# Causal attention with row maxima: 12 key differences per pass in place of 14, and a new order of the pass

## The chip, the cores and the metric

The kernel runs on one core of one Trainium2 chip. The metric is device time in microseconds. The engines are TensorE (PE, matmuls; PEld, its weight loads), VectorE (DVE), ScalarE (ACT), GpSimd (POOL) and SyncE (SP), which issues the DMAs.

## The reference

One transformer layer on x of 4 x 2048 x 256: a layer norm, causal attention with 16 heads of 16 dimensions, and a feed-forward branch with ternary weights, both added to x. What matters here is the attention:

```python
q_lat = (x @ Wq_down).reshape(b, t, H, L)
...
q = jnp.concatenate([q_c, _apply_rope(q_e, cos, sin)], axis=-1)
k = jnp.concatenate([k_c, _apply_rope(k_e, cos, sin)], axis=-1)
scores = jnp.einsum('bhqd,bhkd->bhqk', q, k) * scale
scores = jnp.where(causal[None, None], scores, -jnp.inf)
att = jax.nn.softmax(scores, axis=-1)
y = jnp.einsum('bhqk,bhkd->bhqd', att, v)
y = y.transpose(0, 2, 1, 3).reshape(b, t, c)
return y @ Wc
```

## The kernel before

A first stage makes Q, K and V and the feed-forward branch, and stores them in HBM. The attention stage follows, and only this one is touched. It works in 16 passes (`quad` in the code), each for 4 heads of one batch entry. A pass sees the 2048 positions as 4 query tiles (c = 0 to 3) of 512 and 16 rows of 128 (t = 0 to 15).

The softmax needs the maximum of each row before the Exp. So each pass computes its scores twice. First with the queries along the partitions, into three PSUM banks `sm`, where VectorE takes the maxima ("fills" or "entries", list `SEQ`). Then with the keys along the partitions, into two PSUM banks `st` of 1024 columns, where ScalarE takes the Exp into `prob` ("units"); these scores already carry the row maxima as extra rows of Q. From `prob` TensorE makes the weighted sums of V in one bank `pv` (36 steps), which ScalarE copies to `Y` (line 1335) when a query tile is done, 4 times in a pass.

The entries of `SEQ` have roles, each with a line of VectorE's:
- "plain" (line 1438): the maximum of 512 scores of one head, one row block t and one block k of 512 keys, read from a bank.
- "edge" (line 1421): a block on the diagonal, with a mask added.
- "paired" (line 1433): the maxima of key blocks 0 and 1 at once. TensorE multiplies the queries with the difference of the two key blocks (`DK`, line 1542, two heads in one `st` bank), ScalarE takes its positive part into one of three buffers `excess` (line 1345, Relu), and VectorE adds that to the scores of block 0 and takes the maximum, in an instruction and a reading of its accumulator. `by_difference` says for which query tile c, head pair hp and row t this is done. Elsewhere blocks 0 and 1 are two plain entries.
- "rows" (lines 1527, 1381, 1383): the maxima of one of three groups of query tiles (tiles 0 and 1, tile 2, tile 3) are transposed on TensorE and split by VectorE in two halves `mh` and `ml`, which SP loads into Q with eight DMAs (line 1101). The first scores of the group's first tile wait for them.
- "project" (lines 1503 and 1399): a piece of the output projection of an earlier batch entry, at the places `PROJECT_AT`.

TensorE takes all this in one order, written out by hand as the string `TIMETABLE`, which each pass but the last plays from start to end: m is the next entry, x the next difference, s the next unit of scores, w the next step of weighted sums. Entries and differences run ahead of the scores: a pass begins at entry 58 (`AHEAD`) and plays the first 58 entries of the next pass; the first `XAHEAD` differences are likewise those of the next pass. The last pass plays the same string without what belongs to a next pass (`LAST`), with projections put in. The fill of a bank waits for VectorE to have read the fill three before, a unit or difference for ScalarE to have read the one two before:

```python
pe.wait_ge(sm_read, quad * NE + e + 1)
dst = sm[(slot * NE + e) % SM]
...
pe.wait_ge(exp_done, quad * UNITS_RUN + number + 1)
```

VectorE takes the entries and ScalarE the units and differences in the order of the same string. Two matmuls on different halves of the array's rows (heads g = 0 and 1 of a pair) can stream side by side, so the string's order also sets how often they do.

Of the kernel before, what the change touches and what calls it, by code (L numbers as in the profile page):

```python
# [765 lines left out]
GROUP_OF = {c: n for n, cs in enumerate(GROUPS) for c in cs}  # L766
LATE = 4
LEAD = 7
PROJECT_AT = (64, 75, 87, 99)
EXCESSES = 3  # L770
ROWS_LOADED = 16 * 2 * G

# [4 lines left out]

def by_difference(c, hp, t):

    return c == 3 or c == 2 and (hp == 0 or t % 2 == 1)  # L780


def maxima_sequence():


    sequence = []
    for n, cs in enumerate(GROUPS):
        blocks = []
        for t in range(SUB * cs[0], SUB * (cs[-1] + 1)):
            c, place = divmod(t, SUB)  # L790
            for hp in range(G // 2):
                pair = by_difference(c, hp, t)
                for k in range(c):
                    if pair and k == 1:
                        continue
                    role = "paired" if pair and k == 0 else "plain"
                    blocks += [(role, ((2 * hp + g, t, k, 0),)) for g in range(2)]
            pairs = range(G // 2)
            if place == 1:
                blocks += [("edge", tuple((2 * hp + g, t, c, hp * 2 * P) for hp in pairs)) for g in range(2)]  # L800
            elif place == 2:
                blocks += [("edge", ((2 * hp + g, t - 2, c, 0), (2 * hp + g, t, c, P))) for hp in pairs for g in range(2)]
            elif place == 3:
                blocks += [("edge", ((2 * hp + g, t, c, 0),)) for hp in pairs for g in range(2)]
        last = blocks[-1]
        sequence += blocks[:LATE] + [("rows", (n - 1) % NG)] + blocks[LATE:-1] + [last + ("ends", n)]
    for s in reversed(range(SUB)):
        sequence.insert(PROJECT_AT[s], ("project", s))
    return sequence
# [29 lines left out]
def score_units():  # L839
# [25 lines left out]


TIMETABLE = (
    "wsmmswxmmwmsmsmmsmmswmmsmxwxmmsmwmxmsmmsmmsmwsmmsmwsmmsmwmxmxmmsmmxw"
    "msmsmwsmmmxmswsmmsmsmmsmwmsmsmwmmsmswsmmmswxmmswsmmsmwsmmsmwsmsmmxwm"
    "smmswmsmmswsmmmswxmwmssmmwsmsmmmswsmmswsmmmswsmmswsmmmswsmmswsmsmmms"  # L870
    "wxmmmswsmmswmsmmxwmsmmswxmmms"
)


# [829 lines left out]
```

## Time and profile before

| what | value |
|---|---|
| median of 3 runs | 1908.34 us (1906.18 to 1909.17) |
| the profiled execution | 1908.34 us, span 1906.5 us |
| mean granted TensorE clock | 0.978 |
| attention stage | from about 500 us to the end |
| a pass | about 82.4 us |

A row of a view of instructions gives a line, an engine, an operation, what it writes and reads, its count, its busy time and its mean, and the idle time of the engine just before it. In the view in order of time a row begins with its start and its length in us.

### The profile page before, as it was taken

Reading aid. Unit: us, or ns where it says so; the run is one execution under the profiler, and the core shown is the slowest. Engines: PE = TensorE matmul, PEld = TensorE weight load, DVE = VectorE, ACT = ScalarE, POOL = GpSimd, SP = SyncE. Lnnn points to the kernel's source line nnn. Section 1 sums busy time; section 2 is a strip of 40 time slices with the busy share of each in tenths; the row PEclk is TensorE's granted clock in tenths of the full one; section 3 lists DMA queues with packets and bytes.
Section 4 is the critical chain, followed back from the end, with each engine's and each line's share of the span. In section 5 each row is a group of like instructions: output and inputs, shape, how many; then the busy total and the mean of one; then the engine's idle time right before and its main releaser. Section 6 shows DMA issues by size and latency. Waiting matters only on the chain.

```text
span 1906.5 us, 41847 instructions
## 1 busy us (share of the span) xinstructions
PE 1830.2 (96%) x13879; PEld 697.9 (37%) x13879; DVE 1679.5 (88%) x4770; ACT 1583.0 (83%) x1916; POOL 539.6 (28%) x648
## 2 busy tenths in 40 slices
PE   6799999999889999999999999999999999999998
PEld 6455655655512222222332323223232322323223
DVE  5699999999789999999999999999999999999961
ACT  2476676667339999999999999999999999999994
POOL 0121122112161332415234141432414144241220
PEclk8899999999959999999999999999999999999999
DMA  4033233335344043141423314152341415324112
GB/s 177 26 97 105 78 97 105 85 90 119 92 99 64 18 64 53 27 64 22 85 38 74 58 44 64 43 95 36 66 64 39 71 37 94 46 57 64 36 43 71
DMA packets 160324, 129.01 MB, mean 68 GB/s; under 512 B 95344, under 2 KB 144752, under 8 KB 159768
## 3 DMA queue, kind: packets, MB, share of 16 engines
q1 hardware_dynamic: 160152, 126.88, 30.9%
q8 instruction: 89, 1.46, 0.3%
q14 instruction: 83, 0.68, 0.1%
HBM read 74.60 MB, written 42.98 MB: 62 GB/s over the span
## 4 chain that ended last, share of the span: by engine, by line
PE 45%; ACT 10%; issue 7%; DVE 5%; DMA 3%; SPq 2%; POOL 1%; DVEq 0%; ACTq 0%; POOLq 0%
PE pv L1570 18%; PE st L1555 11%; PE sm L1532 10%; ACT prob L1352 8%; PE sm L1503 3%; PE st L1542 2%; DVE sm L1433 2%; DMA scratch_i<-inverse 2%; ACT excess L1345 1%; DVE sm L1421 1%; SPq L953 1%; DVE pm L1438 1%; DVE pm L1421 1%; DVE pm L1433 1%; PE sm L1527 0%
## 5 line engine op out<-in xcount | busy, mean ns | idle before, releaser
L1352 ACT ACTIVATE prob<-st 128x1024 f32<-128x1024 f32 x1088 | 1047.6, 1028 | 52.7 <-PE st L1555 43.6
L1570 PE MATMUL pv<-prob,V 128*32 128x512 f32 (+3 forms) x5120 | 587.1, 540 | 0.3 <-ACT Y L1335 0.2
L1421 DVE CUSTOM_DVE_ANT_0 sm<-sm,mask 128x256 f32<-128x256 f32 (+3 forms) x1024 | 474.1, 521 | 32.4 <-PE sm L1532 28.2
L1532 PE MATMUL sm<-K,Q 48*128 48x512 f16 (+3 forms) x2112 | 477.9, 348 | 16.8 <-DVE pm L1421 7.1
L1555 PE MATMUL st<-Q,K 50*128 50x512 f16 (+3 forms) x2560 | 475.4, 352 | 13.5 <-ACT prob L1352 8.4
L1438 DVE TENSOR_REDUCE pm<-sm 128x1 f32<-128x512 f32 x640 | 412.8, 684 | 38.8 <-PE sm L1532 35.2
L1311 POOL TENSOR_SCALAR_AFFINE_SELECT prob<-prob 128x256 f32<-128x256 f32 (+1 forms) x448 | 191.5, 441 | 865.3 <-ACT prob L1352 855.8
L1433 DVE CUSTOM_DVE_ANT_0 sm<-sm,excess 128x512 f32<-128x512 f32 x448 | 301.5, 712 | 15.6 <-PE sm L1532 14.7
L1532 PEld LDWEIGHTS sm<-K,Q 48*128 48x128 f16 x2112 | 151.4, 94 | 325.1 <-DVE pm L1433 109.6
L1555 PEld LDWEIGHTS st<-Q,K 50*128 50x128 f16 x2560 | 125.0, 93 | 369.2 <-ACT prob L1352 269.8
L1345 ACT ACTIVATE excess<-st 128x1024 f32<-128x1024 f32 x218 | 220.3, 1025 | 8.7 <-DVE pm L1438 5.1
L1570 PEld LDWEIGHTS pv<-prob,V 128*32 128x32 f32 x5120 | 107.4, 108 | 174.5 <-issue 153.4
L1421 DVE DVE_READ_ACCUMULATOR2_ANT pm<- 128x1 f32 x1024 | 145.0, 142 | 0.2
L653 ACT ACTIVATE g<-bank 128x512 f32<-128x512 f32 x128 | 76.7, 599 | 56.1 <-PE bank L727 56.1
L688 PE MATMUL bank<-wWP,gh 128*128 128x256 f16 x512 | 113.6, 273 | 0.0
L688 PE MATMUL bank<-wWP,gl 128*128 128x256 f16 x512 | 113.5, 273 | 0.0
L1542 PE MATMUL st<-DK,Q 48*128 48x512 f16 x448 | 97.9, 389 | 5.5 <-POOL DK L1264 4.2
L538 DVE SCALAR_TENSOR_TENSOR gl<-g,wlnw,gh 128x512 f16<-128x512 f32 x128 | 92.2, 759 | 9.4 <-ACT gh L656 9.4
L473 POOL TENSOR_TENSOR frs<-fve,wmhalf 128x4 f32<-128x4 f32 x16 | 16.3, 1018 | 283.3 <-DVE fve L610 283.3
L656 ACT ACTIVATE gh<-g,wlnw 128x512 f16<-128x512 f32 x128 | 93.6, 731 | 0.0
L658 ACT ACTIVATE g<-g 128x512 f32<-128x512 f32 x128 | 81.5, 636 | 0.0
L727 PE MATMUL bank<-xh,wWF 128*128 128x512 f16 x256 | 78.6, 389 | 1.5 <-DVE xl L532 1.5
(169 smaller groups left out, 1944.7 us busy)
## 6 DMA issues: line engine op xcount, KB each, us to landing
Q<-scratch_q SPq DMA_DIRECT2D x102, 128.0 KB, 4.5
K<-scratch_k SPq DMA_DIRECT2D x102, 128.0 KB, 7.2
x<-in_x SPq DMA_DIRECT2D x16, 512.0 KB, 4.5
scratch_v<-Rt SPq DMA_DIRECT2D x64, 128.0 KB, 2.0
scratch_r<-Rt SPq DMA_DIRECT2D x16, 512.0 KB, 3.2
V_raw<-scratch_v SPq DMA_DIRECT2D x16, 512.0 KB, 10.3
Yc<-Y SPq DMA_DIRECT2D x124, 64.0 KB
spread<-scratch_i SPq DMA_DIRECT2D x124, 64.0 KB, 2.3
```

Of the source, the lines that this page charges most:

```text
L656: act.activation(gh[:, hc - 1, :], g[:, hc - 1, 0, :], ACT.Copy, scale=w["lnw"][:, hc - 1:hc])\
L688: pe.matmul(bank[s][:, 0:C], lhsT=x[:, hc, s * P:(s + 1) * P], rhs=w["WP"][:, hc, :], start=hc + k == 0, stop=hc + k == HC)
L1311: pool.affine_select(out=x, in_=x, compare_op=ALU.is_ge, fill=0.0, base=0, pattern=[[0, count], [1, P]], channel_multiplier=-1).then_inc(m ...
L1345: act.activation(excess[((slot + ahead) % SLOTS * NX + k) % EXCESSES][:, :, :], st[number % ST][:, :, :], ACT.Relu)\
L1352: act.activation(prob_of(quad, k)[:, :, :], st[number % ST][:, :, :], ACT.Exp).then_inc(exp_done, 1)
L1421: i = dve.tensor_tensor_reduce(x, x, mask[:, CH - block_width(t, k):], 1.0, -3e38, ALU.add, ALU.max, best(h, t, k))
L1433: dve.tensor_tensor_reduce(bank[:, :], bank[:, :], excess[(slot * NX + r) % EXCESSES][:, h % 2, :], 1.0, -3e38, ALU.add, ALU.max, best(h, ...
L1438: dve.tensor_reduce(out=best(h, t, k), in_=bank[:, :], axis=AX.X, op=ALU.max).then_inc(sm_read, 1)
L1532: i = pe.matmul(dst[:, at:at + width], lhsT=Q[slot][r, h // 2, t * P:(t + 1) * P], rhs=K[slot][r, h // 2, k * CH:k * CH + width], start=Tr ...
L1542: i = pe.matmul(st[number % ST][:, g, :], lhsT=Q[slot][rows[g], h // 2, t * P:(t + 1) * P], rhs=DK[slot][rows[g], h // 2, :], start=True, ...
L1555: i = pe.matmul(st[number % ST][:, a, at:at + width], lhsT=K[slot][r, hp, j * P:(j + 1) * P], rhs=Q[slot][r, hp, (c + 1) * CH - width:(c + ...
L1570: i = pe.matmul(pv[2 * DH * h:2 * DH * (h + 1), CH - width:CH], lhsT=V[quad % VSLOTS][:, j, h, :], rhs=prob_of(quad, u)[:, h % 2, at:at + ...
```

## The change

`by_difference` no longer takes the second head pair (hp = 1) of query tile 2 at t = 9 and t = 11. So two differences fall away, with their two matmuls on `DK` and one Relu each; four paired entries become eight plain ones. A pass has 119 entries in place of 115, and 12 differences in place of 14; `XAHEAD` falls from 6 to 4. The second projection piece moves by two entries, and the string is another one. It now holds 119 m, 12 x, 68 s and 36 w; before it held 115, 14, 68 and 36.

```diff
-PROJECT_AT = (64, 75, 87, 99)
+PROJECT_AT = (64, 77, 87, 99)
...
 def by_difference(c, hp, t):
 
-    return c == 3 or c == 2 and (hp == 0 or t % 2 == 1)
+    return c == 3 or c == 2 and hp == 0
...
 TIMETABLE = (
-    "wsmmswxmmwmsmsmmsmmswmmsmxwxmmsmwmxmsmmsmmsmwsmmsmwsmmsmwmxmxmmsmmxw"
-    "msmsmwsmmmxmswsmmsmsmmsmwmsmsmwmmsmswsmmmswxmmswsmmsmwsmmsmwsmsmmxwm"
-    "smmswmsmmswsmmmswxmwmssmmwsmsmmmswsmmswsmmmswsmmswsmmmswsmmswsmsmmms"
-    "wxmmmswsmmswmsmmxwmsmmswxmmms"
+    "mwmxmmswsmmxmxmmsmwmmssmwmmsmswsmmwsmsmmmxmmsmsmwxmmsmwxmmsmsmsmmmsw"
+    "smmsmwsmsmmwsmmxmmmsmxwmsmwsmsmmwsmmmswxmmsmwsmmswmsmmxwsmsmmsmwsmms"
+    "wmsmmxwmsmmswmmsmswmsmmwmssmwmmsmswmsmsmwsmmsmwmmssmwmsmmswsmmsmwmsm"
+    "smwmsmmswmsmmmswmsmmswmsmxmwmsms"
 )
```

In VectorE's order, at row t = 11 of query tile 2 (the bank and buffer numbers are those of the second pass), four maxima with a difference stood ahead of a projection piece (line 1396 is its stand-in in the first passes). Before:

```order
L1433 ISA sm2,pm<-sm2,excess2 128x512
L1433 ISA pm 128x1
L1433 ISA sm0,pm<-sm0,excess2 128x512
L1433 ISA pm 128x1
L1433 ISA sm1,pm<-sm1,excess0 128x512
L1433 ISA pm 128x1
L1433 ISA sm2,pm<-sm2,excess0 128x512
L1433 ISA pm 128x1
L1396 COPY idle<-sm0 128x1
```

Now two of them are left, and four plain maxima stand behind the piece:

```order
L1433 ISA sm0,pm<-sm0,excess0 128x512
L1433 ISA pm 128x1
L1433 ISA sm1,pm<-sm1,excess0 128x512
L1433 ISA pm 128x1
L1396 COPY idle<-sm2 128x1
L1438 TENSOR_REDUCE pm<-sm0 128x1
L1438 TENSOR_REDUCE pm<-sm1 128x1
L1438 TENSOR_REDUCE pm<-sm2 128x1
L1438 TENSOR_REDUCE pm<-sm0 128x1
```

In ScalarE's order, the rows from the copy of Y that closes query tile 2 over the one that closes tile 3 to the one that closes tile 0 of the next pass (a count behind x tells how many stand in a row). Before:

```order
L1335 ACTIVATE Y<-pv 128x512
L1352 ACTIVATE prob<-st 128x1024 x18
L1345 ACTIVATE excess<-st 128x1024
L1352 ACTIVATE prob<-st 128x1024 x4
L1345 ACTIVATE excess<-st 128x1024
L1352 ACTIVATE prob<-st 128x1024 x2
L1345 ACTIVATE excess<-st 128x1024
L1352 ACTIVATE prob<-st 128x1024 x3
L1345 ACTIVATE excess<-st 128x1024
L1335 ACTIVATE Y<-pv 128x512
L1352 ACTIVATE prob<-st 128x1024 x5
L1345 ACTIVATE excess<-st 128x1024 x2
```

Now:

```order
L1335 ACTIVATE Y<-pv 128x512
L1352 ACTIVATE prob<-st 128x1024 x23
L1345 ACTIVATE excess<-st 128x1024
L1352 ACTIVATE prob<-st 128x1024 x2
L1345 ACTIVATE excess<-st 128x1024
L1352 ACTIVATE prob<-st 128x1024 x2
L1345 ACTIVATE excess<-st 128x1024 x2
L1352 ACTIVATE prob<-st 128x1024
L1335 ACTIVATE Y<-pv 128x512
L1352 ACTIVATE prob<-st 128x1024 x5
L1335 ACTIVATE Y<-pv 128x512
```

In this part of the pass the Relus have moved to its end, and none stands between the last two copies, where before there were two.

In TensorE's order, the end of the stretch from the transposed row maxima of the last group to the first scores of query tile 3 (the last unit of tile 2 is the row 128x256 x4, so the next row of L1555 is that first one). Before:

```order
L1532 MATMUL sm<-K,Q 128x512 x2
L1542 MATMUL st<-DK,Q 128x512 x2
L1570 MATMUL pv<-prob,V 32x512 x4
L1532 MATMUL sm<-K,Q 128x512
L1555 MATMUL st<-Q,K 128x384
L1555 MATMUL st<-Q,K 128x128
L1555 MATMUL st<-Q,K 128x384
L1555 MATMUL st<-Q,K 128x128
L1532 MATMUL sm<-K,Q 128x512 x2
L1555 MATMUL st<-Q,K 128x256 x4
L1570 MATMUL pv<-prob,V 32x512 x4
L1532 MATMUL sm<-K,Q 128x512
```

Now:

```order
L1532 MATMUL sm<-K,Q 128x512 x2
L1542 MATMUL st<-DK,Q 128x512 x2
L1570 MATMUL pv<-prob,V 32x512 x4
L1532 MATMUL sm<-K,Q 128x512
L1555 MATMUL st<-Q,K 128x256 x4
L1532 MATMUL sm<-K,Q 128x512 x2
L1555 MATMUL st<-Q,K 128x512 x2
```

In both, the transposition (line 1527) stands above these rows: in the string it is the m at place 120 before and at place 127 now, counted from 0, and the first scores of tile 3 are the s at place 142 and 147. A weighted sum less stands between them, and one unit less.

## Rows read from the trace of the kernel before

**Rows 1.** The page, part 1: busy time, share of the span, instructions.

```profile
PE 1830.2 (96%) x13879; PEld 697.9 (37%) x13879; DVE 1679.5 (88%) x4770; ACT 1583.0 (83%) x1916; POOL 539.6 (28%) x648
```

**Rows 2.** In order of time: ScalarE's copies of Y between passes and quarters.

```profile
650.16 0.59 ACT L1335 ACTIVATE Y<-pv 128x512 f32<-128x512 f32 x1
...
979.53 0.59 ACT L1335 ACTIVATE Y<-pv 128x512 f32<-128x512 f32 x1
...
987.91 0.60 ACT L1335 ACTIVATE Y<-pv 128x512 f32<-128x512 f32 x1
...
1009.23 0.60 ACT L1335 ACTIVATE Y<-pv 128x512 f32<-128x512 f32 x1
...
1031.53 0.59 ACT L1335 ACTIVATE Y<-pv 128x512 f32<-128x512 f32 x1
...
1061.94 0.59 ACT L1335 ACTIVATE Y<-pv 128x512 f32<-128x512 f32 x1
...
1805.53 0.59 ACT L1335 ACTIVATE Y<-pv 128x512 f32<-128x512 f32 x1
```

**Rows 3.** Windows: length, busy by engine (PE, PEld, DVE, ACT, POOL), clock, DMA.

```profile
979.50:1061.90 82.40, 81.43 (x663) 24.35 (x660) 77.07 (x240) 79.73 (x87) 28.14 (x36) 1.00 0.32 59
```

**Rows 4.** In order of time: instructions of ScalarE and VectorE back to back.

```profile
902.65 1.95 ACT L1345 ACTIVATE excess<-st 128x1024 f32<-128x1024 f32 x2
904.50 1.02 ACT L1352 ACTIVATE prob<-st 128x1024 f32<-128x1024 f32 x1
905.40 0.60 ACT L1335 ACTIVATE Y<-pv 128x512 f32<-128x512 f32 x1
905.88 1.04 ACT L1345 ACTIVATE excess<-st 128x1024 f32<-128x1024 f32 x1
...
908.60 0.69 DVE L1433 CUSTOM_DVE_ANT_0 sm<-sm,excess 128x512 f32<-128x512 f32 x1
909.20 0.14 DVE L1433 DVE_READ_ACCUMULATOR2_ANT pm<- 128x1 f32 x1
...
910.10 1.29 DVE L1438 TENSOR_REDUCE pm<-sm 128x1 f32<-128x512 f32 x2
```

**Rows 5.** Lines by form, VectorE, 979.5 to 1061.9: busy us, mean ns.

```profile
L1438 DVE TENSOR_REDUCE pm<-sm 128x1 f32<-128x512 f32 x40 | 25.8, 685 | 2.1 <-PE sm L1532 2.0
L1433 DVE CUSTOM_DVE_ANT_0 sm<-sm,excess 128x512 f32<-128x512 f32 x29 | 19.5, 712 | 1.2 <-PE sm L1532 1.1
...
L1421 DVE CUSTOM_DVE_ANT_0 sm<-sm,mask 128x384 f32<-128x384 f32 x16 | 9.6, 599 | 0.0
...
L1421 DVE CUSTOM_DVE_ANT_0 sm<-sm,mask 128x128 f32<-128x128 f32 x16 | 5.0, 315 | 0.6 <-PE sm L1532 0.4
```

**Rows 6.** The chain from 979.5 to 1061.9: shares, pieces in order of time.

```profile
by line: PE pv L1570 30.4%; PE st L1555 18.5%; PE sm L1532 18.1%; ACT prob L1352 8.5%; issue 7.3%; PE sm L1503 5.2%; PE st L1542 3.0%; DVE sm L1433 2.9%; ACT excess L1345 1.8%; DVE sm L1421 1.1%; DVE pm L1438 0.8%; DVE pm L1433 0.7%; DVE pm
...
992.35 0.22 PE sm L1532 x2
...
993.00 0.99 PE pv L1570 x8
...
1024.83 0.39 ACT prob L1352
...
1049.40 0.14 DVE sm L1433
```

**Rows 7.** In order of time: from the last group's row maxima to its scores.

```profile
1017.91 0.33 PE L1527 MATMUL sm<-ident,m 128*128 128x128 f32 x1
...
1019.19 0.27 DVE L1381 TENSOR_SCALAR mh<-sm 16x128 f16<-16x128 f32 x1
...
1022.37 2.42 SPq L1101 DMA_DIRECT2D Q<-ml  x4
...
1026.11 0.60 PE L1555 MATMUL st<-Q,K 50*128 50x512 f16 x2
```

**Rows 8.** Line 1117, the load of the sums: who waited, time to landing.

```profile
  DVE inverse L1389: 0.2, 1
...
DMA to landing us min/median/max: 1.6/1.8/3.0
```

**Rows 9.** Windows, from 1800 us to the end: columns as in rows 3.

```profile
1800.00:1907.00 107.00, 97.09 (x701) 35.45 (x697) 50.16 (x151) 78.26 (x85) 18.91 (x36) 0.98 0.19 54
```

More of the change, by code:

```diff
@@ L867 @@
 TIMETABLE = (
-    "wsmmswxmmwmsmsmmsmmswmmsmxwxmmsmwmxmsmmsmmsmwsmmsmwsmmsmwmxmxmmsmmxw"
-    "msmsmwsmmmxmswsmmsmsmmsmwmsmsmwmmsmswsmmmswxmmswsmmsmwsmmsmwsmsmmxwm"
-    "smmswmsmmswsmmmswxmwmssmmwsmsmmmswsmmswsmmmswsmmswsmmmswsmmswsmsmmms"
-    "wxmmmswsmmswmsmmxwmsmmswxmmms"
+    "mwmxmmswsmmxmxmmsmwmmssmwmmsmswsmmwsmsmmmxmmsmsmwxmmsmwxmmsmsmsmmmsw"
+    "smmsmwsmsmmwsmmxmmmsmxwmsmwsmsmmwsmmmswxmmsmwsmmswmsmmxwsmsmmsmwsmms"
+    "wmsmmxwmsmmswmmsmswmsmmwmssmwmmsmswmsmsmwsmmsmwmmssmwmsmmswsmmsmwmsm"
+    "smwmsmmswmsmmswmsmmswmsmxmwmsms"
 )
```

## The prediction

> **What bounds the kernel now.** I read the page first: VectorE is busy for 88% of the span, ScalarE for 83%, TensorE's matmuls for 96% [rows 1]. These shares mix a first stage with the attention stage, so they decide nothing. The second view is ScalarE's copy of Y, which closes each quarter of a pass. From the last copy of the first pass at 650.16 us to the last copy of the fifteenth at 1805.53 us there are 14 passes in 1155.4 us, 82.5 us each [rows 2]. A pass is the unit of this prediction, since the table that changes is played once in a pass.
>
> The third view is the busy time in one such pass, 82.4 us long: ScalarE 79.7, VectorE 77.1, at a granted clock of 1.00 [rows 3]. Both look nearly full, but busy times overstate the work, since an instruction begins before the one ahead of it has ended. Rows that stand back to back give the real step. Two Relus and the Exp behind them start 1.85 us apart, so 0.92 each; an Exp gives way after 0.90; a copy of Y after 0.48. Two plain maxima take 1.29 us where one takes 0.685, so the second costs 0.61. A maximum with its difference added gives way to the reading of its accumulator after 0.60 us [rows 4, 5]. I take 0.915 for a unit of ScalarE, that is a Relu or an Exp. A pass has 82 of them and 4 copies: 75.0 + 1.9 = 77 us. VectorE's 108 maxima and its short instructions come to about 74 us when each is counted by such a step. So ScalarE has some 5 us of slack in a pass, VectorE some 8.
>
> The fourth view is the chain in that pass. TensorE's lines hold 75% of it, ScalarE's 10%, VectorE's 5%, and 7% is issue [rows 6]. This does not make TensorE the slow one: it takes everything in one order, two score banks ahead of ScalarE and three maxima banks ahead of VectorE, so whoever is late stops it and through it the other. The reader is to see that the chain leaves TensorE in both directions: for ScalarE from 1024.83 us on, for VectorE from 1049.40 us on.
>
> **The change, part by part.** Each removed difference is one Relu of ScalarE and one pair of matmuls on TensorE; its two paired maxima become four plain ones. For two of them, in a pass:
> - ScalarE: 2 x 0.915 = 1.8 us less.
> - VectorE: 8 plain at 0.61 in, 4 paired at 0.60 out: 4.9 - 2.4 = 2.5 us more (2.3 if a paired one costs 0.65, between its 0.60 step and its mean of 0.712 [rows 5]). I take 2.4.
> - TensorE: two pairs of difference matmuls leave, four maxima fills come. A pair of fills costs 0.22 us in the chain [rows 6]; a lone fill costs between half of that and all of it. I take a pair of difference matmuls at the same 0.22. So 0.44 leaves and 0.44 to 0.88 comes: 0 to 0.4 us more. I take 0.2, as the new table has fills both ways.
>
> ScalarE was the fullest engine, now VectorE is. What that is worth depends on where in a pass it falls, so I counted both tables by the four quarters that the copies of Y close, and summed by the steps above. Before, the quarters hold 8 units and 12 fills, 21 and 32, 22 and 30, 31 and 41, and last 8.4, 21.3, 22.3 and 30.4 us [rows 2]. ScalarE's sums (one copy in each) are 7.8, 19.7, 20.6 and 28.8 us, VectorE's 7.5, 20.0, 19.9 and 26.6; the larger ones add to 77.2. After, they hold 5 and 8, 21 and 32, 22 and 32, 32 and 47; ScalarE's sums are 5.1, 19.7, 20.6, 29.8, VectorE's 5.3, 19.9, 21.1, 29.9; the larger ones add to 76.2. So the bound by quarters falls by 1.0 us, not by 1.8. The pass stands 5.2 us above its bound now, 6 to 9% in each quarter; I let this excess stay.
>
> The moved work adds one wait that I can place. The row maxima of the last group are transposed on TensorE, split by VectorE, sent by SP as eight DMAs into Q, and the scores of the last query tile wait for them. In the profiled pass the transpose began at 1017.91 us, the split at 1019.19, the last four DMAs were issued from 1022.37 to 1024.79, and the first score matmul of that tile began at 1026.11 [rows 7]. The trace gives no landing for these DMAs. The nearest row, the load of the sums, lands 1.8 us after its issue [rows 8]; the last of the eight began some 0.6 us before 1024.79 (a quarter of 2.42), so by this estimate the rows arrive at about 1026.0, just when they are needed. The new table puts three weighted sums and 6 units between the two places, in place of four and 7. One weighted sum is 0.99 us of the chain [rows 6], so the distance of 8.2 us falls to about 7.1. The wait is 1.1 us if the split comes as late as now, 1.28 us behind the transpose; it is 0.2 if VectorE has one edge of 0.31 + 0.60 us [rows 5] fewer in hand, as the new order suggests (one edge fill less stands close ahead of the transpose). I take 0.3; 1.1 stays for the range. Behind that waiting matmul stand all of TensorE's later fills, so ScalarE and VectorE would run dry together.
>
> Three things I cost at nothing. The last pass has its own plan, with 8 Relus before and after but four maxima more: VectorE is busy for 50 of the last 107 us [rows 9], which covers their 2.4 us; without that cover they are paid once. Ahead of the first pass VectorE takes 58 entries either way, and the two Relus that leave there stood beside a ScalarE that waited. The late inverse of the sums now stands 13 entries behind the second group's split, before 17. That is over 7 us of VectorE's work, beside 5 us of DMA issue and 1.8 of landing for its load, for which VectorE waited 0.2 us in the whole run [rows 8]; if the cover failed, it would be some tenths in each pass.
>
> The sum for a full pass is -1.0 + 0.2 + 0.3 = -0.5 us. Fifteen passes play this table: -7.5 us. The profiled execution took 1908.34 us, its span being 1906.5, and equals the median of the runs shown. So 1901 us.
>
> Here a rule can be weighed. The Trainium skill, Perfetto Trace Analysis, section Identifying the Most-Contended Engine, says that the engine with the highest occupancy is the one to optimise first, and that matmul busy time is no good measure for TensorE. By its first half ScalarE's relief would count in full, which is the first rival below. Its second half agrees with the trace, where the matmuls are busy for 81.4 of 82.4 us [rows 3] while TensorE is stopped by both others.
>
> **The rivals.** *ScalarE alone decides.* Then the pass falls by ScalarE's 1.8 us, 15 times, to 1881 us. For it speaks its busy time of 79.7 us; against it that VectorE would now hold 76 us of work behind the same kind of handshake, and that the chain already runs along VectorE in places. Chance 0.05.
>
> *Nothing is left.* Three engines within 2 us of each other lose more to each other than one that is clearly fullest. If 0.25 to 0.75 us more is lost in a pass, the time is 1904.5 to 1912. For it: ScalarE at 75, VectorE at 76, and a TensorE with nothing taken off. Chance 0.30.
>
> *Slower: the rows of the last group come late.* With 1.1 us of wait and 0.3 us more excess the sum is -1.0 + 0.2 + 1.4 = +0.6, so 1917 us; wait and excess together decide from 0.8 us on, where the balance is zero. Against it: the split can come forward. Chance 0.16. *Slower: VectorE becomes the bound.* If its idle 5.3 us of a pass stay beside it, its 2.4 us are paid in full, 1944 us; half of that gives 1926. Against it: much of that idle time lies behind a TensorE that ScalarE held. Chance 0.11.
>
> **How the numbers follow.** The likeliest case is a small gain, 1892 to 1904.5 us, chance 0.38, with 1901 as its sum. Faster by over 0.2% (below 1904.5; 0.2% is about what a measurement of this kernel can tell from no change) is this case and ScalarE's: 0.43. Within 0.2%: 0.30. Slower: 0.27. Cases of both signs hold most of the chance, so the range reaches from 1889, the bound's 1.0 us with a little less excess, to 1920, past the late rows and short of VectorE's half price.
>
> **What would show it.** Right: a pass of about 82.0 us; 12 Relus and 48 plain maxima in it; ScalarE's busy time near 77.9, VectorE's near 79.5; more of the chain along VectorE than along ScalarE; a gap of some tenths before the first scores of the last tile. Wrong: a pass near 80.6 us (ScalarE alone); a repeated gap of 1 us before those scores, with both engines idle; VectorE's idle time still at 5 us and the pass at 84.

## The result and the profile after

The changed kernel takes 1920.11 us (median of 6 runs, 1919.07 to 1926.52), the kernel before 1908.76 beside it (6 runs, 1904.14 to 1913.56). The ratio is 1.0065, with a 95% interval of 1.0043 to 1.0088: slower by 0.65%, where 1901 us and a small gain were forecast. The time lies just above the upper end of the range.

The profiled execution took 1919.28 us, its span being 1917.6. The page, part 1:

```profile
PE 1838.2 (96%) x13879; PEld 700.7 (37%) x13879; DVE 1714.0 (89%) x4770; ACT 1566.8 (82%) x1884; POOL 538.5 (28%) x648
```

Against [rows 1] ScalarE is busy for 16 us less, VectorE for 35 us more and TensorE's matmuls for 8 us more. ScalarE's copies of Y, in order of time:

```profile
651.91 0.63 ACT L1335 ACTIVATE Y<-pv 128x512 f32<-128x512 f32 x1
...
984.90 0.60 ACT L1335 ACTIVATE Y<-pv 128x512 f32<-128x512 f32 x1
...
990.13 0.59 ACT L1335 ACTIVATE Y<-pv 128x512 f32<-128x512 f32 x1
...
1012.11 0.59 ACT L1335 ACTIVATE Y<-pv 128x512 f32<-128x512 f32 x1
...
1035.17 0.59 ACT L1335 ACTIVATE Y<-pv 128x512 f32<-128x512 f32 x1
...
1068.37 0.60 ACT L1335 ACTIVATE Y<-pv 128x512 f32<-128x512 f32 x1
...
1819.95 0.60 ACT L1335 ACTIVATE Y<-pv 128x512 f32<-128x512 f32 x1
```

Fourteen passes now take 1168.0 us, 83.4 each, where [rows 2] had 82.5. These 12.6 us are more than the whole loss of span, 11.1: the first pass ends 1.8 us later, and what follows the fifteenth is 3.3 us shorter. The profiled pass has quarters of 5.2, 22.0, 23.1 and 33.2 us, in place of 8.4, 21.3, 22.3 and 30.4. The first and the last belong together, since the copy between them has only moved along the string; they went from 38.8 to 38.4. The loss stands in the two middle quarters, 0.7 and 0.8 us.

Windows of the changed kernel (length, then busy time of PE, PEld, DVE, ACT and POOL, granted clock, DMA share, GB/s), first an early pass, in which one of the four projection pieces does real work (in the passes ahead of it none does), then the profiled one with all four:

```profile
818.80:901.40 82.60, 80.02 (x656) 23.81 (x653) 78.32 (x240) 78.44 (x86) 28.07 (x36) 1.00 0.28 46
984.90:1068.40 83.50, 82.06 (x658) 24.80 (x659) 79.03 (x239) 78.90 (x86) 28.05 (x36) 1.00 0.32 58
```

The same early pass of the kernel before, with none:

```profile
814.80:897.00 82.20, 78.99 (x654) 22.75 (x651) 76.05 (x242) 79.50 (x87) 28.14 (x36) 1.00 0.30 46
```

The early passes differ by 0.4 us; those that begin at 651.91 and 650.16 us, with no piece in either, take 82.4 and 82.3. The profiled ones take 83.5 against 82.4 [rows 3]. The granted clock is 1.00 in all of these windows. One more early pass of the changed kernel, also without a piece, is out of line:

```profile
734.30:818.80 84.50, 81.03 (x654) 23.51 (x651) 78.14 (x241) 78.41 (x86) 28.05 (x36) 0.98 0.28 45
```

The kernel before took 82.3 there. From 743.5 to 747.0 us TensorE's granted clock was 0.51, the lower of its two levels (1.2 GHz in place of 2.4), after TensorE had been busy for 8.4 of 9.2 us. The trace of `b_projrows`, a kernel made from the one before, has such a fall at 823 us, so these 2.2 us, as far as the clock cost them, don't tell the strings apart. Of the 12.6 us some 10 stand in the eleven passes with four pieces. So the larger part of the loss appears only once the projection pieces do real work.

ScalarE's waits in the profiled pass (engine, line and what it waited for: us in total, times, longest). Now:

```profile
ACT prob L1352 <- PE st L1555: 3.2, 11, 0.5
ACT excess L1345 <- PE st L1542: 0.3, 1, 0.3
ACT excess L1345 <- DVE pm L1433: 0.3, 1, 0.3
```

Before, from 979.5 to 1061.9:

```profile
ACT prob L1352 <- PE st L1555: 1.5, 6, 0.3
ACT excess L1345 <- DVE pm L1438: 0.3, 1, 0.3
```

ScalarE is busy for 0.83 us less [rows 3] and waits 2.0 us more, nearly all of it for TensorE's scores. This rise is not by itself the loss: in the early passes, which differ by 0.4 us, ScalarE's waits had risen too, from 1.9 to 3.4 us. VectorE's waits for TensorE fell instead, from 4.8 us in the same passes to 2.8. The chain of the pass, by line, has half of the share of ScalarE's Exps that [rows 6] had, and the load of the rows is new in it:

```profile
by line: PE pv L1570 32.4%; PE sm L1532 19.5%; PE st L1555 16.3%; PE sm L1503 5.2%; SPq L1101 4.9%; issue 4.5%; ACT prob L1352 4.2%; PE st L1542 3.5%; DVE sm L1421 3.0%; DMA Q<-ml 1.9%; DVE pm L1438 1.5%; DVE sm L1433 1.3%; DVE pm L1421 1.2
```

### The profile page after: what moved, and what is told of

Same layout as the page of the kernel before. It is cut to its first block, busy times and chain, and to the rows that moved or that the text cites. A ratio compares the mean times of both kernels' runs of the same rounds, so it can differ in the third digit from the quotient of the medians.

```text
span 1917.6 us, 41688 instructions
## 1 busy us (share of the span) xinstructions
PE 1838.2 (96%) x13879; PEld 700.7 (37%) x13879; DVE 1714.0 (89%) x4770; ACT 1566.8 (82%) x1884; POOL 538.5 (28%) x648
## 4 chain that ended last, share of the span: by engine, by line
PE 53%; ACT 5%; DVE 5%; SPq 4%; issue 4%; DMA 2%; POOL 1%; ACTq 0%; DVEq 0%; POOLq 0%
PE pv L1570 22%; PE sm L1532 13%; PE st L1555 12%; ACT prob L1352 4%; PE sm L1503 4%; SPq L1101 3%; PE st L1542 2%; DVE sm L1421 2%; DMA Q<-ml 1%; DVE pm L1438 1%; ACT excess L1345 1%; DVE pm L1421 1%; DVE sm L1433 1%; PE sm L1527 0%; SPq L1112 0%
## 5 line engine op out<-in xcount | busy, mean ns | idle before, releaser
L1352 ACT ACTIVATE prob<-st 128x1024 f32<-128x1024 f32 x1088 | 1061.3, 1025 | 79.7 <-PE st L1555 71.2
L1532 PE MATMUL sm<-K,Q 48*128 48x512 f16 (+3 forms) x2176 | 523.5, 351 | 11.7 <-DVE pm L1438 3.5
L1438 DVE TENSOR_REDUCE pm<-sm 128x1 f32<-128x512 f32 x768 | 492.2, 683 | 23.7 <-PE sm L1532 15.8
L1555 PE MATMUL st<-Q,K 50*128 50x512 f16 (+3 forms) x2560 | 469.6, 352 | 18.5 <-DMA Q<-ml 6.8
L1532 PEld LDWEIGHTS sm<-K,Q 48*128 48x128 f16 x2176 | 156.9, 95 | 370.8 <-DVE pm L1438 171.0
L1433 DVE CUSTOM_DVE_ANT_0 sm<-sm,excess 128x512 f32<-128x512 f32 x384 | 261.7, 713 | 24.0 <-PE sm L1532 20.6
L1555 PEld LDWEIGHTS st<-Q,K 50*128 50x128 f16 x2560 | 127.0, 94 | 302.8 <-ACT prob L1352 211.3
L1345 ACT ACTIVATE excess<-st 128x1024 f32<-128x1024 f32 x188 | 191.8, 1022 | 12.5 <-PE st L1542 5.3
L1542 PE MATMUL st<-DK,Q 48*128 48x512 f16 x384 | 85.2, 391 | 9.3 <-ACT prob L1352 4.6
(169 smaller groups left out, 1920.1 us busy)
```

The costliest lines, as they stand in the source:

```text
L1345: act.activation(excess[((slot + ahead) % SLOTS * NX + k) % EXCESSES][:, :, :], st[number % ST][:, :, :], ACT.Relu)\
L1352: act.activation(prob_of(quad, k)[:, :, :], st[number % ST][:, :, :], ACT.Exp).then_inc(exp_done, 1)
L1433: dve.tensor_tensor_reduce(bank[:, :], bank[:, :], excess[(slot * NX + r) % EXCESSES][:, h % 2, :], 1.0, -3e38, ALU.add, ALU.max, best(h, ...
L1438: dve.tensor_reduce(out=best(h, t, k), in_=bank[:, :], axis=AX.X, op=ALU.max).then_inc(sm_read, 1)
L1532: i = pe.matmul(dst[:, at:at + width], lhsT=Q[slot][r, h // 2, t * P:(t + 1) * P], rhs=K[slot][r, h // 2, k * CH:k * CH + width], start=Tr ...
L1542: i = pe.matmul(st[number % ST][:, g, :], lhsT=Q[slot][rows[g], h // 2, t * P:(t + 1) * P], rhs=DK[slot][rows[g], h // 2, :], start=True, ...
```

## The experiments

The gain or loss of each is given against 1920.1 us for kernels made from the changed one, and against the runs of the kernel before on the same chip (1908.4 to 1909.5) for those made from it. The theories were named as the study went on. The first ones are the prediction's own: late rows, VectorE as the bound, the larger of ScalarE and VectorE. Theory C: TensorE paces the pass. Theory D: no engine paces alone. Theory P: the places of the projections starve ScalarE.

### Late rows, and VectorE's added work

`a_late2` and `b_late6` change one number, `LATE`, the place of a group's rows among the fills that follow it; `INVERT_EARLY` is held at 6.

```diff
-LATE = 4
+LATE = 2          (a_late2, from the changed kernel)
+LATE = 6          (b_late6, from the kernel before)
```

> The changed kernel, with the entries that transpose and split the row maxima standing two entries earlier behind their group (LATE 2 in place of 4), so that the load for the last query tile starts some 2 us earlier. Theory 'late rows': the 0.9 us for which TensorE stood before the first scores of the last tile goes, 15 times, so about 1907 us. Theory 'VectorE is the bound': the wait only soaks up time that is lost anyway, so 1916 to 1920 us.

> The kernel before, with those entries two places later (LATE 6), some 1.6 us of the pass. Theory 'late rows': before, the rows arrived just in time, so nearly all of the delay is paid, 15 or 16 times: 1925 to 1932 us. Theory 'VectorE is the bound': the wait is soaked up, 1908 to 1912 us.

The wait that the prediction placed is there. In the changed kernel, in order of time, around the first scores of the last tile:

```profile
1022.96 0.33 PE L1527 MATMUL sm<-ident,m 128*128 128x128 f32 x1
...
1023.57 0.27 DVE L1381 TENSOR_SCALAR mh<-sm 16x128 f16<-16x128 f32 x1
...
1026.75 2.42 SPq L1101 DMA_DIRECT2D Q<-ml  x4
...
1030.26 0.39 PE L1555 MATMUL st<-Q,K 50*128 50x512 f16 x2 [0.34 <-DMA Q<-ml]
```

From the transpose to the scores are 7.3 us, with a wait of 0.34 for the rows; the split starts 0.61 us behind the transpose, where it took 1.28 [rows 7]. With the rows two fills earlier that wait is gone, the profiled pass takes 83.2 us, and the run 1919.21 (ratio to before 1.0049, 1.0032 to 1.0067): 1 us less. The 0.3 us of the profiled pass would be 4.5 us in fifteen passes; the spread of the runs leaves either open. The edit also puts two fills between the transposition of the row maxima and the second projection, and a wait of ScalarE's there (shown under the places of the projections) is gone with it. So the 0.3 us is what both together are worth. In the old string, two fills later cost 27 us (1935.76, 1.0129, 1.0107 to 1.0151), with this wait in the same pass:

```profile
PEld st L1555 <- DMA Q<-ml: 1.1, 1, 1.1
PE st L1555 <- DMA Q<-ml: 0.8, 1, 0.8
```

Fifteen times this wait is 16 us, so the moved entries cost more there than the wait. Late rows can cost as the rival said, but in the changed kernel they are between a tenth and four tenths of the loss.

`a_short` reads 128 of 512 columns in the eight maxima that came in with the change (the other columns are left out).

```diff
-dve.tensor_reduce(out=best(h, t, k), in_=bank[:, :], ...)
+cols = P if t in (9, 11) and h >= 2 else CH
+dve.tensor_reduce(out=best(h, t, k), in_=bank[:, 0:cols], ...)
```

> The changed kernel; the eight plain maxima that it adds read 128 columns of their bank in place of 512 (the rest of those maxima is left out), which takes about 8 x 0.4 = 3.2 us off VectorE in a pass and leaves the order and all other work. Theory 'VectorE is the bound': 2.4 us or more come back in a pass, 1875 to 1884 us. Theory 'late rows': the load still comes late, so little comes back, 1910 to 1917 us.

1920.78 us, ratio 1.005 (1.0037 to 1.0064): nothing. The window of its profiled pass shows VectorE 2.8 us shorter and the pass at 83.4:

```profile
986.40:1069.80 83.40, 81.85 (x659) 24.58 (x659) 76.19 (x240) 78.89 (x85) 28.13 (x36) 1.00 0.31 58
```

VectorE's added time is not what the change pays.

### The share of the differences alone, in the old string

`b_share` takes over `by_difference` alone. Two x leave the old string at the places of the differences that fall away, and `mm` is put in twice, behind the fills that were paired; nothing else of it moves.

```diff
-    return c == 3 or c == 2 and (hp == 0 or t % 2 == 1)
+    return c == 3 or c == 2 and hp == 0
...
-    "wsmmswxmmwmsmsmmsmm...smmmswxmwmssmm...swmsmmxwmsmmswxmmms"
+    "wsmmswxmmwmsmsmmmmsmm...smmmswmwmssmm...swmmmsmmxwmsmmswmmms"
```

> The kernel before with 12 differences in place of 14, in its own order: two x are taken out of the string and two pairs of m put in where the new entries fall. This is the change without the new order, by hand and not tuned. Theory 'late rows': the places of the row maxima and the scores are as before, so the moved work alone is seen, minus 1.0 to 0 us in a pass: 1893 to 1909 us. Theory 'VectorE is the bound': its 2.4 us are paid at least in half, 1926 to 1944 us.

2007.34 us, ratio 1.0509 (1.0485 to 1.0533), passes of 88.8 us. This string was made by hand and is only one of many, so its size says little of the share; it shows that an order written for the old share doesn't carry the new one.

### The order, without a change of work

`a_even` and `b_even` swap five neighbouring letters, an m with a w, so that fewer stretches between two weighted sums end on a half-array matmul alone. In the changed kernel:

```diff
-    "mwmxmms...mmsmsmwxmms...smsmmwsmmms...smmsmwmmssm...wmsmmswmsm..."
+    "wmmxmms...mmsmswmxmms...smsmwmsmmms...smmswmmmssm...wmsmmsmwsm..."
```

> The changed kernel with five fills of the row maxima's banks moved across the weighted sum beside them in the row of work (five pairs of letters swapped; no instruction is added, removed or resized). In the new row more stretches of TensorE between two weighted sums hold an odd number of half-array matmuls, so that the last one runs alone for about 0.19 us (half of the 381 ns that a 48x512 fill shows while two share the array). Theory C, TensorE paces the pass: the swaps take out 5 such ends and one stretch at the start, some 1.1 us a pass, 15 passes: 1900 to 1906 us. Rival, ScalarE or VectorE paces, or the late load of the rows: nothing that they do changes, 1917 to 1922 us. Rival, the place of the fills was right for VectorE: slower than 1922.

> The kernel before with the same kind of swap at five places of its own row of work (two odd ends and three shorter ones, some 0.65 us of TensorE a pass). Theory C: 1897 to 1902 us. Rivals in which another engine paces: 1907 to 1911.

1947.88 us (1.0212, 1.0186 to 1.0238) and 1935.32 (1.0149, 1.0123 to 1.0176): 28 and 27 us slower, on the other side from theory C's forecast. No instruction was added. In the changed kernel ScalarE's waits for scores in the profiled pass rose from 3.2 us to 4.4:

```profile
ACT prob L1352 <- PE st L1555: 4.4, 14, 0.5
```

A sum over TensorE's work does not rank two strings. Five pairs of letters out of 235 letters weigh more than the whole change.

### What each engine's time is worth

Three kernels take work off one engine at a few places; six take it off evenly, in passes 1 to 15, with every instruction in its place. `a_pe_short` and `b_pe_short`: the projection matmuls over 128 of 256 columns. `a_act_short`: four Exps over 256 of 1024. The `_act_all`, `_dve_all` and `_pe_all` kernels: every Exp over 480 of 512 columns of a half; plain and paired maxima over 456 of 512; 24 weighted sums over 448 of 512. `a_all` does the last three together. The columns named are left out of the computation.

```diff
+cols = P if g < NCH - TC else C                  (a_pe_short, b_pe_short)
-i = pe.matmul(dst[:, 0:C], ..., rhs=Wc[r, a, :], ...)
+i = pe.matmul(dst[:, 0:cols], ..., rhs=Wc[r, a, 0:cols], ...)
...
+cols = P if k in (20, 30, 40, 50) else CH        (a_act_short)
+cols = CH - 32 if quad else CH                   (a_act_all, b_act_all)
-act.activation(prob_of(quad, k)[:, :, :], st[number % ST][:, :, :], ACT.Exp)
+act.activation(prob_of(quad, k)[:, :, 0:cols], st[number % ST][:, :, 0:cols], ACT.Exp)
...
+cols = slice(0, CH - 56 if quad else CH)         (a_dve_all, both kinds of maxima)
...
+cut = 64 if width == CH and n != STEP_AT[c] and quad else 0     (a_pe_all, b_pe_all)
-pv[..., CH - width:CH], ..., rhs=prob_of(quad, u)[:, h % 2, at:at + width]
+pv[..., CH - width + cut:CH], ..., rhs=prob_of(quad, u)[:, h % 2, at + cut:at + width]
```

> The changed kernel with the 16 projection matmuls of a pass over 128 of their 256 columns (the other half of the projected block is left out). By the 405 ns of one over 256 columns this takes some 3.2 us off TensorE in the 12 passes that project, and leaves ScalarE and VectorE as they are (busy 78.9 and 79.0 in a pass of 83.5). Theory C: 2 to 3.2 us in each of these passes, 1881 to 1896 us. Rival, ScalarE or VectorE paces: 1917 to 1922. Rival, no single engine paces, each relief gives a share: about half, 1900.

> The kernel before with the 16 projection matmuls of a pass over 128 of 256 columns (half of the projected block is left out), as was done to the changed kernel, where the passes came from 83.4 to 82.4 us. If the old row hides the projections and the new one does not (passes without them took 82.3 before and 82.4 to 82.6 after, passes with them 82.5 and 83.4): 0 to 0.2 us a pass, 1905 to 1909. If TensorE's 3.2 us count alike in both rows: some 10 us less, 1896 to 1900.

The relief was smaller than expected: the four matmuls of a piece take 1.13 us together over 256 columns, and 0.71 over 128, so a pass of four pieces loses 1.7 us and not 3.2. In `a_pe_short`:

```profile
987.11 0.71 PE L1504 MATMUL sm<-Wc,Yc 128*128 128x128 f32 x4
```

The changed kernel came to 1910.27 us (1.0017, 1.0004 to 1.003), 10 us less; the kernel before to 1905.77 (0.9994, 0.9978 to 1.0009), 3 us less. The profiled passes, first of `a_pe_short`:

```profile
980.90:1063.40 82.50, 81.10 (x661) 24.59 (x659) 78.56 (x240) 78.50 (x86) 28.13 (x36) 1.00 0.32 59
```

and of `b_pe_short`:

```profile
976.50:1058.70 82.20, 80.54 (x662) 24.04 (x659) 76.66 (x242) 79.52 (x88) 28.05 (x36) 1.00 0.31 59
```

Of the 1.7 us the new string gives back 1.0 a pass, the old one 0.2. With half the projections the two strings stand at 82.5 and 82.2, nearly as far apart as their early passes.

> The changed kernel with 4 of the 69 Exps of a pass over 256 of 1024 columns (the rest of these four blocks of weights is left out). From 1024 ns at 1024 columns and 597 ns at 512 each is about 0.64 us shorter: ScalarE does 2.6 us less in a pass. Rival, ScalarE paces: some 38 us less, 1880 to 1890 us. Theory C: what TensorE waits for ScalarE at these four places only, 0 to 0.3 us a pass, 1914 to 1921. Rival of shares: about 1907.

1916.41 us (1.0047, 1.0028 to 1.0066): 4 us of 39.

> The changed kernel with every Exp of passes 1 to 15 over 480 of the 512 columns of each half (the last 32 columns of each block of weights are left out). From 1024 ns at 1024 columns and 597 ns at 512, 0.053 us off each of 69: ScalarE does 3.7 us less in a pass, spread evenly. If the larger of ScalarE and VectorE sets each quarter, as the prediction had it, a quarter or more where ScalarE is the larger shortens: 10 to 25 us off, 1895 to 1910. Theory C, TensorE paces: at most 0.3 us a pass, 1915 to 1920. Theory D, no engine paces alone and each hand-over of a bank costs: about half of 3.7 a pass, 1892.

> The kernel before with every Exp of passes 1 to 15 over 480 of the 512 columns of each half (the last 32 columns of each block of weights are left out): ScalarE does 3.7 us less in a pass, as in the changed kernel, which that gave 10 us. The prediction's bound, the larger of ScalarE and VectorE in each quarter: a pass of the old row comes down to VectorE's time, 1 to 2.6 us, 1870 to 1894. Theory D, no engine paces alone: about 10 us, 1895 to 1902. TensorE's order alone: 1906 to 1911.

> The changed kernel with the 48 plain and 24 paired maxima of a pass (1 to 15) read over 456 of 512 columns (the last 56 are left out). By the edge maxima, 714 ns at 512 columns and 595 ns at 384, 0.05 us off each of 72: VectorE does 3.7 us less in a pass, spread evenly. Larger of ScalarE and VectorE: 10 to 40 us off, 1880 to 1910. Theory C: 1917 to 1921. Theory D: about half of 3.7 a pass, 1892.

> The changed kernel with 24 of the 36 weighted sums of a pass (1 to 15) over 448 of 512 columns (the first 64 columns of these sums are left out). From 29.8 us for 28 sums of 512 columns and 3.4 us for 4 of 384, 0.11 us off each: TensorE does some 2.6 us less in a pass, spread evenly, with every instruction in its place. Theory C: 2 to 2.6 us a pass, 1880 to 1890. Larger of ScalarE and VectorE: 1917 to 1921. Theory D: about half of 2.6 a pass, 1900.

> The kernel before with 24 of the 36 weighted sums of a pass (1 to 15) over 448 of 512 columns (the first 64 columns of these sums are left out): TensorE does some 2.6 us less in a pass, as in the changed kernel, where that gave 14.4 us. If TensorE is no part of the bound in the old row, as the prediction's bound by ScalarE and VectorE had it: 1905 to 1909. If TensorE counts alike in both rows: 1892 to 1896. If less in the old one, which hides the projections: 1896 to 1904.

> The changed kernel with the shorter Exps, maxima and weighted sums of passes 1 to 15 together (the same columns left out as in the three kernels apart, which gave 10.0, 4.6 and 14.4 us, 29.0 in sum). If each hand-over has a fixed price and the reliefs only add up: 1888 to 1894 us. If the three engines are near enough to each other that each takes over where one is relieved: well over the sum, 2.6 to 3.7 us a pass for 15 passes, 1865 to 1881.

| kernel | taken off, us a pass | time, us | ratio to before (95%) | gain, us | profiled pass, us |
|---|---|---|---|---|---|
| a_act_all | ScalarE 3.5 | 1910.11 | 1.0002 (0.9986 to 1.0018) | 10.0 | 83.5 to 83.0 |
| b_act_all | ScalarE 3.3 | 1896.29 | 0.9939 (0.9914 to 0.9963) | 12.2 | 82.4 to 81.7 |
| a_dve_all | VectorE 3.6 | 1915.47 | 1.0029 (1.0011 to 1.0048) | 4.6 | 83.5 to 83.0 |
| a_pe_all | TensorE 2.4 | 1905.69 | 0.9981 (0.9968 to 0.9993) | 14.4 | 83.5 to 82.2 |
| b_pe_all | TensorE 2.4 | 1892.50 | 0.9901 (0.9869 to 0.9934) | 17.0 | 82.4 to 81.2 |
| a_all | all three | 1889.31 | 0.9886 (0.9852 to 0.9919) | 30.8 | 83.5 to 81.0 |

What was taken off is read from the busy time of ScalarE and VectorE in the windows against the profiled passes of the kernels they were made from, and for TensorE from the length of a weighted sum, 1.06 us, which became 0.96, times 24. Two of these windows, `a_act_all`:

```profile
982.70:1065.70 83.00, 81.61 (x658) 24.71 (x659) 78.69 (x239) 75.38 (x86) 28.11 (x36) 1.00 0.31 58
```

and `b_act_all`:

```profile
972.80:1054.50 81.70, 80.75 (x663) 24.48 (x660) 76.91 (x242) 76.42 (x87) 28.06 (x36) 1.00 0.33 59
```

In `b_act_all` ScalarE fell below VectorE, and the pass gave 0.7 of 3.3 us. Its waits grew as its work shrank, by 2.6 us in the pass (1.8 to 4.4):

```profile
ACT prob L1353 <- PE st L1556: 3.6, 13, 0.4
ACT excess L1345 <- PE st L1543: 0.4, 2, 0.2
ACT excess L1345 <- DVE pm L1439: 0.4, 1, 0.4
```

Per us taken off, 15 passes, the runs gave: TensorE 0.40 us in the new string and 0.47 in the old, ScalarE 0.19 and 0.25, VectorE 0.09. Together they gave 30.8 us, where the three apart add to 29.0. So they add up: it is not that three engines of nearly equal length take over from each other. Each gain is uncertain by some 3 to 5 us, so TensorE's price is clearly above VectorE's, and ScalarE's lies between them less surely. Theory C's full price is out. So is the prediction's bound: it gives the weighted sums nothing, and their relief was worth 14 and 17 us; it gives VectorE's relief 10 to 40 us, and that was worth 5. For ScalarE's relief the bound misses by little (1910.11 against 1895 to 1910, 1896.29 against 1870 to 1894). Theory D holds in kind, and its half is right for TensorE and too high for the other two.

### The places of the projections

The second projection of the changed kernel stands right behind the transposition of the row maxima (entry 78 behind entry 77); before, two entries lay between (73 and 76). In order of time, the changed kernel:

```profile
990.61 1.95 ACT L1352 ACTIVATE prob<-st 128x1024 f32<-128x1024 f32 x2
990.61 0.33 PE L1527 MATMUL sm<-ident,m 128*128 128x128 f32 x1
...
991.09 1.13 PE L1503 MATMUL sm<-Wc,Yc 128*128 128x256 f32 x4
...
992.16 0.60 PE L1542 MATMUL st<-DK,Q 48*128 48x512 f16 x2
...
992.85 1.02 ACT L1345 ACTIVATE excess<-st 128x1024 f32<-128x1024 f32 x1 [0.30 <-PE st L1542]
```

ScalarE has two units in its two banks when TensorE turns to the transposition. TensorE is back with the next difference 1.55 us later (990.61 to 992.16), and ScalarE has run dry for 0.30 us. The kernel before at its own second projection:

```profile
988.39 1.04 ACT L1345 ACTIVATE excess<-st 128x1024 f32<-128x1024 f32 x1
988.40 1.13 PE L1503 MATMUL sm<-Wc,Yc 128*128 128x256 f32 x4
...
989.29 2.89 ACT L1352 ACTIVATE prob<-st 128x1024 f32<-128x1024 f32 x3
...
989.49 0.58 PE L1555 MATMUL st<-Q,K 50*128 50x512 f16 x2
```

TensorE is away for 1.09 us (988.40 to 989.49), and ScalarE goes on from its Relu through three Exps without a gap.

Three kernels move projections by `PROJECT_AT` alone:

```diff
-PROJECT_AT = (64, 77, 87, 99)
+PROJECT_AT = (64, 81, 87, 99)      (a_proj81)
+PROJECT_AT = (64, 81, 87, 102)     (a_projfit)
...
-PROJECT_AT = (64, 75, 87, 99)
+PROJECT_AT = (64, 73, 87, 99)      (b_projrows)
```

> The changed kernel with the second projection of a pass four fills later in the sequence (81 in place of 77), so that it no longer stands right behind the transposition of the row maxima, but between two scores. Theory P, the places of the projections starve ScalarE in the new row: the 0.4 us that a pass with projections loses at the second one comes back in 12 passes, 1913 to 1917 us. Rival, the new row is longer everywhere: 1917 to 1922. Rival, any move of a fill hurts this row, as the swapped letters did: 1925 to 1950.

> As a_proj81, with the fourth projection moved too (102 in place of 99), to where one score stands right ahead of it and one right behind. Theory P: 0.7 us a pass of the 0.9 in 12 passes, 1909 to 1914 us. Rival, longer everywhere: 1917 to 1922. Rival, any move hurts: 1925 to 1950.

> The kernel before with its second projection moved up (73 in place of 75), behind the transposition of the row maxima and the weighted sum that follows it. Theory P: ScalarE runs dry there, 0.4 to 1.3 us in each of 12 passes, 1913 to 1925 us. Rival, the old row hides the projections wherever they stand: 1907 to 1911.

`a_proj81` took 1935.47 us (1.0149, 1.0115 to 1.0182) and `a_projfit` 1957.69 (1.0264, 1.0228 to 1.0299), slower where theory P forecast a gain, as the rival said by which any move of a fill hurts this string. The profiled pass of `a_proj81` takes 84.1 us. ScalarE's rows in it:

```profile
991.61 1.95 ACT L1352 ACTIVATE prob<-st 128x1024 f32<-128x1024 f32 x2
993.42 1.06 ACT L1345 ACTIVATE excess<-st 128x1024 f32<-128x1024 f32 x1
994.56 1.02 ACT L1352 ACTIVATE prob<-st 128x1024 f32<-128x1024 f32 x1
996.06 1.02 ACT L1352 ACTIVATE prob<-st 128x1024 f32<-128x1024 f32 x1 [0.48 <-PE st L1555]
997.59 1.02 ACT L1345 ACTIVATE excess<-st 128x1024 f32<-128x1024 f32 x1 [0.51 <-PE st L1542]
```

At the old place the Relu follows the two Exps 1.81 us after their start, where it took 2.24 in the changed kernel: that wait is gone. At the new place ScalarE waits 0.48 and 0.51 us. There ScalarE holds one Exp when the projection begins, and one score stands between the projection (1.13 us) and a weighted sum (1.06): one unit for two long pieces. But the pass of `a_proj81` without a piece, from 736.2 us on, also takes 82.9 us, where the changed kernel's takes 82.4. So most of its 0.6 us in the profiled pass comes with the moved entries, whether the projection works or not, and the run can't price the place that the projection left. `b_projrows` brings the same pattern into the old string, a difference that comes late behind the transposition, a weighted sum and the projection, with this wait:

```profile
987.76 1.02 ACT L1345 ACTIVATE excess<-st 128x1024 f32<-128x1024 f32 x1 [0.42 <-PE st L1542]
```

It took 1914.33 us (1.0027, 1.0009 to 1.0044): 6 us slower, within theory P's bounds. Here the projection itself is seen to cost: the passes from 647.1 and 729.4 us, without a piece, take 82.3 us as in the kernel before, and the profiled one takes 83.0 in place of 82.4:

```profile
978.40:1061.40 83.00, 81.51 (x662) 24.35 (x659) 77.08 (x242) 79.85 (x88) 28.13 (x36) 1.00 0.31 58
```

Where the pieces delay ScalarE in the changed kernel can be read by setting the pass without a piece beside the profiled one. Its rows, counted from the copy at 651.91 us as the profiled pass is from 984.90:

```profile
659.45 1.06 ACT L1345 ACTIVATE excess<-st 128x1024 f32<-128x1024 f32 x1
...
678.41 0.59 ACT L1335 ACTIVATE Y<-pv 128x512 f32<-128x512 f32 x1
...
701.30 0.59 ACT L1335 ACTIVATE Y<-pv 128x512 f32<-128x512 f32 x1
...
734.27 0.63 ACT L1335 ACTIVATE Y<-pv 128x512 f32<-128x512 f32 x1
```

The Relu behind the second piece starts after 7.54 us without a piece and 7.95 with all four, the copies of Y after 26.5 and 27.2, 49.4 and 50.3, and 82.4 and 83.5. So the 1.1 us arise at several places: 0.4 at the second piece (0.2 in the ten other passes with four pieces), 0.3 up to the first of these copies, most of it behind the piece at 22.4 us, 0.2 up to the next copy, and 0.2 at the end, behind the piece at 80.1 us. In the kernel before the same comparison, of the passes from 650.16 and 979.53 us, gives 0.3 us at the copy that closes the second quarter and 0.1 at the end: most of the delay is made up again.

## Why the prediction was wrong

**The step that failed** is the bound by quarters with a constant excess: "the larger ones add to 76.2. So the bound by quarters falls by 1.0 us", and "I let this excess stay". Neither half holds. In the old string 3.3 us off ScalarE, enough to bring it below VectorE, gave 0.7 us of the pass (`b_act_all`); so ScalarE's time counts for a fifth to a quarter of itself, though it was the larger in three of the four quarters. And the excess over the bound went from 5.2 us to 7.3 (83.5 - 76.2): of these 2.1 us, 1.0 is the fall of the bound that was not paid out, and 1.1 is the longer pass.

**What stands in its place.** Priced by the runs, ScalarE's 1.8 us are worth 0.3 to 0.5 us a pass, VectorE's 2.4 about 0.2, and TensorE's 0 to 0.4 at most 0.2: together -0.3 to +0.1, so about nothing. The passes without projections agree, 82.4 us against 82.3, though they can't part the price of the moved work from that of the new order. The rest came from a term that the prediction left out, although the diff shows it: the projections. Shortened by 1.7 us a pass, they gave back 0.2 in the old string and 1.0 in the new one, as the two kernels with half projections show: the old string hides them, the new one does not. That a piece behind the transposition costs time is shown in the old string (`b_projrows`); in the new one it is 0.2 to 0.4 of the 1.1 us, by the delay of ScalarE, and the rest arises behind the other pieces. Why the new order exposes them is argued from the rows, by the units that ScalarE still holds when a piece begins, and not shown by a run: both moves of pieces in the new string moved other entries too and made it slower, and the share and the order were not parted, since `b_share` has an order of its own.

**ScalarE**: 0.83 us less busy time in the pass, where about 1.8 were forecast (79.7 to 77.9). The count of Relus is right, 12. But a unit that starts behind a wait shows its full 1.02 us, while one that follows on gives way after 0.92 [rows 4], and there are 13 such starts now and 7 before. Six times 0.1 us is 0.6 of the 1.0 that is missing; the rest is open.

**VectorE**: 79.03 us against a forecast of 79.5; right. As the bound it is out (`a_short`, `a_dve_all`). The sign set for that case, 5 us of its idle time in a pass of 84, nearly came all the same (4.5 in 83.5), so it does not tell a bound from an engine that is held up.

**The late rows**: 0.3 us was forecast and 0.34 measured, with the split coming forward as argued. The term was right, and taking it away, together with the wait at the second projection, gave 0.3 us of the profiled pass and 1 us of the run.

**The rivals.** The late rows as a rival gave nearly the right time, 1917 us, but by luck: its wait is three times the one measured, and its added excess 0.3 us against 2.1. "Nothing is left" had the right kind of loss, added excess, but 0.25 to 0.75 us of it, and with a reason that fell: three engines near to each other would have taken over from one another, and `a_all` shows that they don't. ScalarE alone is out by `a_act_all`.

**The rule on contention.** The Trainium skill, Perfetto Trace Analysis, section Identifying the Most-Contended Engine, takes the busiest engine first, and judges TensorE by other measures than its matmuls' busy time. The runs don't bear out its first half: in the new pass VectorE and ScalarE are busy alike (79.03 and 78.90 us), and a us off VectorE was worth 0.09, off ScalarE 0.19. A us off TensorE was worth 0.40. Its matmuls' 82.06 us of busy time would have put it first, as the runs do, so here the measure that the page warns of ranked rightly; how much a us is worth it does not tell. The same page, section Optimization Strategy, says that a gap that repeats can mean too few buffers. It may fit ScalarE's gaps of 0.3 to 0.5 us at two `st` banks; no run here has a third.

No version beat both kernels with all the work done. `a_late2`, 1919 us, is the fastest form of the new string, by 1 us, which these runs don't separate from it.

## What to carry to other kernels

Where one in-order engine feeds two others through two or three buffers, don't bound a stage by the larger of the engines' sums: measure what a us of each is worth, by shortening its instructions evenly with the order left alone. Then look at each long piece of the feeding engine, changed or not, and ask how many units the others still hold when it begins. A string that was fitted to one mix of work must be fitted again as a whole; most of the single moves tried here cost more than the change.

## What was not expected of the hardware

Swapping five neighbouring pairs of TensorE's instructions, with the work unchanged, cost 28 us in one string and 27 in the other. Four projection matmuls of half the columns took 63% of the time (0.71 us for 1.13), and weighted sums of 448 columns 91% (0.96 for 1.06), not 50% and 87.5%.
